# Decoder block on eight cores: the first query group and kv projected by halves of the tokens, Wqkv split on two engines, x and Wqkv loaded in long rows

## The diff under test

x and Wqkv are each loaded by two transfers in place of four, with x, w and d laid out by the host so that a partition's row is contiguous. The small loads behind them are issued after the first half of Wqkv has landed. Of the four low parts of Wqkv, GpSimd forms the even ones and VectorE the odd ones. The first q group and kv are computed as one step of TensorE, the left half of the tokens for both first and then the right half, in two banks. The list ORDER is a new one for the whole kernel; its first five lines are shown.

```diff
-ln1_stats.0 ln1_stats.1 ln1_norm.0 ln1_stats.2 ln1_stats.3 fill.10 ln1_norm.1 split_wqkv.0 ln1_norm.2 turn1.0
-fill.12 turn1.1 split_wqkv.1 fill.13 split_wqkv.2 ln1_norm.3 split_wqkv.3 fill.1 turn1.2 fill.3 turn1.3
-fill.26 q.0 q.1 kv q.2 v q.3 max.0.2 max.0.0 split.0 max.0.1 fill.3 max.0.3 max.1.5 max.1.0 rows.0 max.1.4
-...
+fill.4 ln1_stats.0 fill.10 ln1_stats.1 ln1_norm.0 ln1_stats.2 ln1_stats.3 split_wqkv.0 ln1_norm.1 split_wqkv.1
+ln1_norm.2 split_wqkv.2 ln1_norm.3 turn1.0 fill.26 fill.1 fill.18 turn1.1 fill.2 turn1.2 turn1.3 split_wqkv.3
+fill.7 q.0 q.1 fill.7 kv q.2 q.3 v max.0.2 max.0.0 max.0.3 max.0.1 max.2.4 max.1.0 rows.0 max.1.6 max.1.7
+max.1.4 max.1.2 fill.9 max.1.5 max.1.3 split.0 max.1.1 scores.0.0 scores.0.1 max.2.1 split_wo.0 max.2.8
+values.0.0 split_wo.1 rows.1 max.2.10 max.2.2 max.2.5 scores.0.2 values.0.1 bias max.2.6 max.2.3 max.2.0
+...
@@ sync
-            for tt in range(TT):
-                sp.dma_start(x1[:, tt, :], ap["x"][tt * P:(tt + 1) * P, :]).then_inc(x_loaded[tt], 16)
-            for k in range(KT):
-                sp.dma_start(wqkv_raw[:, k, :], ap["wqkv"][:, k, :]).then_inc(wqkv_loaded[k], 16)
+            for half in range(2):
+                tiles = slice(TT // 2 * half, TT // 2 * (half + 1))
+                sp.dma_start(x1[:, tiles, :], ap["x"][:, tiles, :]).then_inc(x_loaded[half], 16)
+            for half in range(2):
+                rows = slice(KT // 2 * half, KT // 2 * (half + 1))
+                sp.dma_start(wqkv_raw[:, rows, :], ap["wqkv"][:, rows, :]).then_inc(wqkv_loaded[half], 16)
+            sp.wait_ge(wqkv_loaded[0], 16)
             sp.dma_start(mask_raw[:, :, :], ap["consts"][:, 1:3, :]).then_inc(masks_loaded, 16)
@@ gpsimd
             def split_wqkv(k):
+                if k % 2:
+                    return
                 pool.wait_ge(wqkv_hi, k + 1)
@@ scalar
             def split_wqkv(k):
-                act.wait_ge(wqkv_loaded[k], 16)
+                act.wait_ge(wqkv_loaded[k * 2 // KT], 16)
@@ tensor
-            def kv():
-                ps = ring.claim(pe, ("kv",), (k_lo, 1), (v_bias, 1))
+            def first_group():
+                q_ps_, kv_ps_ = ring.claim(pe, ("q", 0), (q_lo, GROUP)), ring.claim(pe, ("kv",), (k_lo, 1), (v_bias, 1))
+                for half in range(2):
+                    cols = slice(half * T // 2, (half + 1) * T // 2)
+                    pe.wait_ge(xT_lo, TT // 2 * (half + 1))
+                    for k in range(KT):
+                        pe.wait_ge((wqkv_lo, wqkv_lo_too)[k % 2], k // 2 + 1)
+                        begin, end = half == 0 and k == 0, half == 1 and k == KT - 1
+                        mm = three(q_ps_[:, cols], wqkv_h[:, k, 0:P], wqkv_l[:, k, 0:P], hT_h[:, k, cols], hT_l[:, k, cols], begin, end)
+                        if end:
+                            mm.then_inc(q_ps, 1)
+                        mm = three(kv_ps_[0:2 * HD, cols], wqkv_h[:, k, D:QKV], wqkv_l[:, k, D:QKV], hT_h[:, k, cols], hT_l[:, k, cols],
+                                   begin, end)
+                mm.then_inc(kv_ps, 1)
+
+            def q(e):
+                if e == 0:
+                    first_group()
+                    return
@@ vector
+            def split_wqkv(k):
+                if k % 2 == 0:
+                    return
+                dve.wait_ge(wqkv_hi, k + 1)
+                dve.tensor_tensor(wqkv_l[:, k, :], wqkv_raw[:, k, :], wqkv_h[:, k, :].bitcast(F32), ALU.subtract).then_inc(wqkv_lo_too, 1)
```

More of the change, by code:

```diff
@@ L68 @@
 ORDER = [tuple(int(part) if part.isdigit() else part for part in step.split(".")) for step in """
-ln1_stats.0 ln1_stats.1 ln1_norm.0 ln1_stats.2 ln1_stats.3 fill.10 ln1_norm.1 split_wqkv.0 ln1_norm.2 turn1.0
-fill.12 turn1.1 split_wqkv.1 fill.13 split_wqkv.2 ln1_norm.3 split_wqkv.3 fill.1 turn1.2 fill.3 turn1.3
-fill.26 q.0 q.1 kv q.2 v q.3 max.0.2 max.0.0 split.0 max.0.1 fill.3 max.0.3 max.1.5 max.1.0 rows.0 max.1.4
-max.1.6 max.1.7 max.1.2 max.1.3 max.1.1 max.2.5 scores.0.0 max.2.1 scores.0.1 max.2.3 rows.1 values.0.0
@@ L73 @@
[L73 to L97, removed]
@@ L98 @@
-main.8 low.8 split.10 down.7 main.9 low.9 hidden.8 hidden.9 down.8 main.10 low.10 hidden.10 yd store.0 down.9
-down.10 store.1 rank.0 rank.1
+fill.4 ln1_stats.0 fill.10 ln1_stats.1 ln1_norm.0 ln1_stats.2 ln1_stats.3 split_wqkv.0 ln1_norm.1 split_wqkv.1
+ln1_norm.2 split_wqkv.2 ln1_norm.3 turn1.0 fill.26 fill.1 fill.18 turn1.1 fill.2 turn1.2 turn1.3 split_wqkv.3
+fill.7 q.0 q.1 fill.7 kv q.2 q.3 v max.0.2 max.0.0 max.0.3 max.0.1 max.2.4 max.1.0 rows.0 max.1.6 max.1.7
+max.1.4 max.1.2 fill.9 max.1.5 max.1.3 split.0 max.1.1 scores.0.0 scores.0.1 max.2.1 split_wo.0 max.2.8
@@ new lines @@
+values.0.0 split_wo.1 rows.1 max.2.10 max.2.2 max.2.5 scores.0.2 values.0.1 bias max.2.6 max.2.3 max.2.0
+max.2.7 values.0.2 scores.0.3 sums.0.0 split_wo.2 scores.1.0 max.2.13 max.2.11 values.0.3 max.2.12 scores.1.1
+max.3.6 max.2.14 scores.1.2 context.0.0 max.2.9 sums.0.1 max.2.15 max.3.1 values.1.0 context.0.1
+split_context.0.0 scores.1.3 scores.1.4 sums.1.0 scores.1.5 values.1.1 values.1.2 rows.2 values.1.3 max.3.10
+split_context.0.1 split_wo.3 context.1.0 max.3.0 split_context.1.0 values.1.4 scores.1.6 max.3.4 ln2_stats.0
@@ new lines @@
+max.3.2 out.0 scores.1.7 max.3.7 values.1.5 scores.2.0 mlp_load values.1.6 values.1.7 ln2_norm.0 sums.1.1
+split_small values.2.0 scores.2.1 max.3.9 context.1.1 split_context.1.1 max.3.8 xmax.0 max.3.15 turn2.0
+scores.2.2 values.2.1 turned2.0 scores.2.3 max.3.5 max.3.12 values.2.2 max.3.3 scores.2.4 max.3.13 scores.2.5
+max.3.11 scores.2.6 scores.2.7 max.3.14 out.1 values.2.3 values.2.4 values.2.5 ln2_stats.1 rows.3 ln2_norm.1
+values.2.6 scores.2.8 scores.2.9 sums.2.0 values.2.7 context.2.0 xmax.1 values.2.8 scores.2.10 sums.2.1
@@ new lines @@
+context.2.1 scores.2.11 turn2.1 scores.3.0 split_context.2.0 wmax_of.0 scores.3.1 scores.3.2 turned2.1
+scores.3.3 values.2.9 values.2.10 values.2.11 split_context.2.1 values.3.0 values.3.1 values.3.2 wmax_of.1
+scores.3.4 scores.3.5 scores.3.6 turned_w.0 out.2 turn_w.0 scores.3.7 turn_w.1 turned_w.1 turn_w.2 ln2_stats.2
+values.3.3 values.3.4 wmax_of.2 turn_w.3 scores.3.8 values.3.5 ln2_norm.2 turned_w.2 scores.3.9 scores.3.10
+wmax_of.3 values.3.6 turned_w.3 sums.3.0 values.3.7 values.3.8 values.3.9 turn2.2 scores.3.11 scores.3.12
@@ new lines @@
+values.3.10 scores.3.13 context.3.0 scores.3.14 values.3.11 values.3.12 load.1 values.3.13 scores.3.15
+values.3.14 split_context.3.0 turned2.2 values.3.15 xmax.2 sums.3.1 turn_d.0 turn_d.2 context.3.1 dmax_of.0
+dmax_of.2 split_context.3.1 out.3 fill.17 load.2 turn2.3 wmax ln2_stats.3 ln2_norm.3 load.3 xmax.3 fill.13
+load.4 s_rows.0 fill.4 amax.0 s_cols.0 q_rows.0 turned_d.0 xp split.1 fill.8 turned_d.2 split.2 fill.11
+rowmax.0 turned2.3 fill.25 fill.2 load.5 quantise.0 w_rows.0 product split.3 undo.0 undo.1 fill.15 load.6
@@ new lines @@
+fill.3 turn_a.0 undo.2 turn_a.2 undo.3 gated_a.0 gated_a.2 turned_a.0 s_rows.1 turned_a.2 amax.1 s_cols.1
+q_rows.1 rowmax.1 w_rows.1 quantise.1 product2 undo2 fill.60 ln3_stats.0 ln3_stats.1 ln3_norm.0 ln3_norm.1
+turn3.0 turn3.1 fill.7 fill.3 split.4 fill.16 low_in router main.0 logits load.9 split.5 main.1 split.6 route
+main.2 load.10 w_turn main.3 y low.0 hidden.0 low.1 low.2 hidden.1 low.3 hidden.2 main.4 hidden.3 low.4
+split.7 down.0 main.5 down.1 hidden.4 low.5 down.2 split.8 hidden.5 down.3 main.6 low.6 main.7 store.0 main.8
@@ L100 @@
+hidden.6 down.4 down.5 split.9 split.10 main.9 down.6 low.7 low.8 hidden.7 hidden.8 main.10 low.9 low.10
+down.7 store.1 hidden.9 hidden.10 down.8 yd down.9 down.10 rank.0 rank.1
 """.split()]
@@ L143, in program @@
 def program(nc, ap, out):
-    def rows_of(a):
-        return a.rearrange("(a p) d -> p a d", p=P)
     with ExitStack() as ctx:
@@ L265, in bank @@
             return got if len(got) > 1 else got[0]
-        x_loaded, ident_loaded, masks_loaded = [sig(f"x_loaded{tt}") for tt in range(TT)], sig("ident_loaded"), sig("masks_loaded")
-        vec_loaded, wqkv_loaded, wo_loaded, small_loaded = sig("vec_loaded"), [sig(f"wqkv_loaded{k}") for k in range(KT)], sig("wo_loaded"), sig("small_loaded")
+        x_loaded, ident_loaded, masks_loaded = [sig(f"x_loaded{half}") for half in range(2)], sig("ident_loaded"), sig("masks_loaded")
+        vec_loaded, wqkv_loaded, wo_loaded, small_loaded = sig("vec_loaded"), [sig(f"wqkv_loaded{half}") for half in range(2)], sig("wo_loaded"), sig("small_loaded")
         w_loaded, d_loaded, xp_loaded = sig("w_loaded"), sig("d_loaded"), sig("xp_loaded")
@@ L277, in program @@
         xT_ps, xT_hi, xT_lo, wqkv_hi, wqkv_lo = sig("xT_ps"), sig("xT_hi"), sig("xT_lo"), sig("wqkv_hi"), sig("wqkv_lo")
+        wqkv_lo_too = sig("wqkv_lo_too")
         kv_ps, k_hi, k_lo, v_bias = sig("kv_ps"), sig("k_hi"), sig("k_lo"), sig("v_bias")
@@ L392, in mlp_load @@
                 sp.wait_ge(q_ps, KT)
-                sp.dma_start(w_raw[:, :, :], rows_of(ap["w"])).then_inc(w_loaded, 16)
```

(22 more changed lines are left out.)

## The program it belongs to

```python
def reference(x, fside, ctx_1024, ...):          # x: 4 x 512 x 512
    x = x + attn(layernorm(x), Wqkv_w, Wqkv_b, out_w, out_b)      # 16 query heads of 32, one k and one v head, causal
    x = x + smooth_quant_mlp(layernorm(x), fside, ctx_1024)       # int8-like, gate/up 512 -> 2 x 256, down 256 -> 512
    x = x + moe_lora_ffn(layernorm(x), W_router, W_gate, W_up, W_down, ...)   # 512 -> 1376 -> 512, top 2 of 8 LoRA experts
    return x

def attn(x, Wqkv_w, Wqkv_b, out_w, out_b):
    qkv = einsum('bsd,ed->bse', x, Wqkv_w) + Wqkv_b               # 512 columns of q, 32 of k, 32 of v
    scores = einsum('bqhd,bkd->bhqk', q, k) / sqrt(32)            # masked, softmax over k
    return einsum('bsd,ed->bse', softmax(scores) @ v, out_w) + out_b
```

## The kernel as it stood

| | |
|---|---|
| median of three runs | 232.46 us |
| the profiled execution's own time | 233.75 us |
| its span on the slowest core | 232.0 us |
| spans of the eight cores | 228.0 to 232.0 us |
| TensorE busy | 190.8 us (82%) |
| VectorE busy | 149.2 us (64%) |
| ScalarE busy | 110.4 us (48%) |
| GpSimd busy | 87.4 us (38%) |
| DMA | 20.24 MB, mean 87 GB/s |

### One profiled run, no edit

One profiled execution on the slowest core, in us unless ns is written; L12 is line 12 of the kernel. 1 busy time (PEld: TensorE's weight loads), 2 busy tenths in 40 slices (PEclk: granted clock), 3 DMA queues, 4 the chain that ended last, 5 costly groups with the idle time before them and its releaser, 6 DMA issues.

```text
span 232.0 us, 4294 instructions; the slowest of 8 cores (228.0 to 232.0 us)
## 1 busy us (share of the span) xinstructions
PE 190.8 (82%) x1686; PEld 156.5 (67%) x1686; DVE 149.2 (64%) x311; ACT 110.4 (48%) x225; POOL 87.4 (38%) x98
## 2 busy tenths in 40 slices
PE   0959968999999999999532933397898999999993
PEld 0847747978777768766322712276798998999971
DVE  2732887899879454645559998778267565656233
ACT  3253989164445568676290244011656456436110
POOL 3770002749520721102199190002849653245000
PEclk9997995599999999999955796558999999999997
DMA  6998420000079300004896000004000036000002
GB/s 150 272 285 258 102 45 1 3 6 1 6 211 309 130 6 3 3 3 152 298 297 281 4 0 0 0 0 170 20 0 3 0 126 228 25 0 3 0 0 90
DMA packets 6503, 20.24 MB, mean 87 GB/s; under 512 B 1388, under 2 KB 2476, under 8 KB 4852
## 3 DMA queue, kind: packets, MB, share of 16 engines
q1 hardware_dynamic: 6340, 19.92, 27.5%
q10 hardware_dynamic: 144, 0.07, 0.1%
HBM read 18.05 MB, written 0.52 MB: 80 GB/s over the span
## 4 chain that ended last, share of the span: by engine, by line
PE 64%; DVE 22%; DMA 4%; issue 3%; ACT 2%; POOL 2%; SPq 1%; DVEq 0%; POOLq 0%
PE banks L669 11%; PE banks L671 10%; PE banks L670 10%; PE banks L759 8%; PE banks L724 6%; PE banks L744 5%; DMA wqkv_raw<-wqkv 4%; PE banks L721 3%; PE banks L742 2%; DVE qst L1003 2%; PE banks L933 1%; DVE tmp_w L1131 1%; DVE xn L1131 1%; PE banks L934 1%; DVE wqT L1140 1%
## 5 line engine op out<-in xcount | busy, mean ns | idle before, releaser
L487 POOL TENSOR_TENSOR low<-raw,high 128x512 fp32r<-128x512 f32 x22 | 30.4, 1401 | 49.7 <-ACT high L608 49.5
L542 ACT ACTIVATE probs<-banks 128x512 f32<-128x512 f32 x40 | 22.7, 595 | 20.9 <-PE banks L744 17.1
L1015 DVE TENSOR_REDUCE negm<-banks 128x1 f32<-128x384 f32 (+3 forms) x44 | 25.9, 635 | 4.2 <-PE banks L724 4.0
L669 PE MATMUL banks<-xT_h,high 128*128 128x256 f32 x88 | 25.1, 285 | 0.0
L670 PE MATMUL banks<-xT_l,high 128*128 128x256 f32 x88 | 24.8, 281 | 0.0
L671 PE MATMUL banks<-xT_h,low 128*128 128x256 f32 x88 | 24.7, 281 | 0.0
L853 PE MATMUL banks<-ident_bf 128*128 128x128 bf16 x183 | 16.7, 264 | 5.3 <-ACT mask_r L499 5.3
L724 PE MATMUL banks<-kst,qst 97*128 97x128 f32 (+3 forms) x64 | 20.1, 401 | 0.0
L853 PEld LDWEIGHTS banks<-ident_bf 128*128 128x128 bf16 x183 | 15.5, 124 | 6.3 <-DMA cst<-consts 5.2
L608 ACT ACTIVATE high<-raw 128x512 fp32r<-128x512 f32 (+1 forms) x33 | 19.0, 640 | 0.1
L669 PEld LDWEIGHTS banks<-xT_h,high 128*128 128x128 f32 x88 | 16.5, 188 | 0.5 <-DVE hd L1237 0.2
(11 more groups left out here) (211 smaller groups left out, 474.2 us busy)
## 6 DMA issues: line engine op xcount, KB each, us to landing
raw<-ffn SPq DMA_DIRECT2D x11, 1060.0 KB, 8.9
wqkv_raw<-wqkv SPq DMA_DIRECT2D x4, 288.0 KB, 9.5
x<-x SPq DMA_DIRECT2D x4, 256.0 KB, 4.3
wo_raw<-wo SPq DMA_DIRECT2D x1, 1024.0 KB, 9.0
w_raw<-w SPq DMA_DIRECT2D x1, 1024.0 KB, 7.2
qst<-qst SPq DMA_DIRECT2D x3, 256.0 KB, 2.9
ga_raw<-ga SPq DMA_DIRECT2D x1, 512.0 KB
d_raw<-d SPq DMA_DIRECT2D x1, 512.0 KB, 10.0
```

The lines of the kernel that those rows point to most:

```text
L487: pool.tensor_tensor(low[i][:, a:b], raw[i][:, a:b], high[i][:, a:b].bitcast(F32), ALU.subtract).then_inc(lo_ready, 1)
L542: act.activation(probs[:, (n - 1) % PROBS, :, :], bank("scores", qt, u).rearrange("p (h q) -> p h q", q=P), ACT.Exp, scale=SCALE).then_inc ...
L669: pe.matmul(to, w_hi, m_hi, start=start, stop=False, skip_group_check=True)
L1015: dve.tensor_reduce(negm[:, qt, h0:h0 + heads], bank("max", qt, u)[:, 0:heads * n].rearrange("p (h n) -> p h n", n=n), AX.X, ALU.max, nega ...
```

## Expected

The start was taken as bound by a chain, not TensorE's total work; q.0 ending 2.8 us earlier and 0.6 us less ScalarE waiting, with later re-ordering counted as nothing, gave 229.1 us, range 226.6 to 231.8.

## On the chip

The kernel now needs 1.4% more time.

The change made the kernel slower: 235.77 us (median of four runs) against 232.28 us, ratio 1.0136, 95% interval 1.0097 to 1.0176. The profiled execution took 235.37 us, its span on the slowest core is 233.6 us.

What follows compares the result with a forecast made beforehand.

Steps and rivals of the forecast that it cites:

- The bound is a chain through the first eviction: Kernel start: Wqkv rounding, x slices and low parts delay q.0; ScalarE then evicts almost without gap until the first max.
- q.0's end at 21.15 us as the time to beat: First q group in the kernel before: q.0 ends at 21.15 us, the start from which the gain was counted.
- The 2.8 us of gain: End of q.0: near 18.4 us in place of 21.15, passed on to the first max and through the following TensorE work.
- the predicted 18.4 us: End of q.0 in the changed kernel, after operands ready near 13 us and a group of 5.7 us.
- Operands of the first group ready near 13 us: Before the first matmuls: Wqkv's last half lands at 10.5 to 11 us, first half's operands ready near 13 us.
- The group takes 5.7 us in all: First TensorE group: q.0 and kv by halves, 48 matmuls of 256 columns every 0.118 us, 5.7 us.
- Moving v behind q.3 takes 0.6 us away: Evictions after q.0: the new place of v removes the 0.6 us in which ScalarE waited for q.3.
- The way to slower: half clock in the first group: TensorE idles first, 48 matmuls take 11.4 us, q.0 ends near 24 us, kernel about 235.5 us; chance of slower 0.08.

## Afterwards

### Why the prediction was wrong

The main cause: kv's matmuls were moved ahead of the first eviction of q, and from that eviction on ScalarE's chain of evictions sets when the max steps may start. In all ten kernels that were profiled the first max comes 14.4 to 14.9 us behind it on the median core, however late it is. q.0 alone took 12 matmuls of 512 columns; the new group takes 48 of 256 columns, one every 0.118 us, and 21 of kv's 24 stand ahead of q.0's last: 2.5 us. From the first matmul to the first eviction it is 5.5 us on the median core (16.75 to 22.30) in place of 3.05 (16.00 to 19.05). In the kernel before, the group alone made the time 1.76% longer, with a wait of TensorE for v in it that the changed kernel does not have; in the changed kernel, kv put back behind q.1 took 0.87%, 2.0 us, off the 1.36%, 3.2 us, that the change costs, and in two other pairs of kernels (with four transfers each for x and Wqkv, and with another order of the first steps) 1.5 us each. The loads cost too: x and Wqkv in two long transfers, with the small loads held and w and d in long rows, made the kernel before 0.6%, 1.4 us, slower. But four transfers put back into the changed kernel gained nothing (ratio 1.0162), so how much of its own loss the loads make is not shown. The group and the loads, each alone in the kernel before, cost more together than the whole change; that the new order and VectorE's share of the splitting give the rest back is only argued. The order from the first max on, alone, changed nothing (1.0017, interval 0.9991 to 1.0042).

Point by point:

- *The bound is a chain through the first eviction, and what q.0's end gains or loses, the first max does too.* Right: q.0's eviction came 3.25 us later, the first max 3.45 us, and the end 2.75 us.
- *q.0's end at 21.15 us as the time to beat.* This step failed. That is the slowest core, which ran part of q.0 at half clock in the profiled execution (233.75 us, 1.3 us above the median of 232.46). The median core evicts at 19.05 us. The 2.8 us of gain were counted from a number that six of eight cores did not have; from 19.05 even the predicted 18.4 us would have been worth only 0.65 us.
- *Operands of the first group ready near 13 us.* This step failed by 3.75 us, the largest miss: the first q matmul came at 16.75, later than the 16.00 of the kernel before. x landed at 6.65 in place of 4.45, since VectorE must now wait for 512 KB and not for 256 KB. On core 0 Wqkv's second half was there only near 12.2 us, not 10.5 to 11. And the sum took each engine's operations by their times alone, not the order of their lists: VectorE had an odd low part of Wqkv and two normalisings ahead of x's first low part, and on core 0 these had to wait for GpSimd's low parts and took 1.50 and 2.07 us, not 0.75 and 0.97. What a better order would gain stays open: with the normalisings put ahead of the splits the first low part of x came 1.65 us earlier, but small matmuls then held TensorE and the time stayed (1.0128).
- *The group takes 5.7 us in all.* Right, 5.5 us to the first eviction. But the prediction set this against a q.0 at half clock, and so missed that it is 2.5 us more than q.0 needs at full clock.
- *Moving v behind q.3 takes 0.6 us away.* Not seen: from the first eviction to the first max it was 14.45 us before and 14.65 after. The first max needs q.2, and ScalarE's wait for q.3 (0.62 us, up to 33.04 on core 4) comes behind q.2's evictions, off that path.
- *The way to slower: half clock in the first group.* It did not happen, the granted clock was 1.00 from 16 to 31 us. The time came out on that side by another way, and that the 235.5 us given for this way lie near the measured 235.77 is luck. With four transfers in place of two, half clock did come, on three of eight cores.

### What to carry to other kernels

Before a matmul is moved ahead, ask which engine's chain starts from the result that it now delays: a group that shares operands with the first result is free for TensorE's total and can still cost its whole length if that first result is what starts the evictions. Read the start of a multi-core kernel on several cores, not only on the slowest one: its rows may hold a disturbance (here a half clock) that the others don't have, and a gain counted from it is a gain only if the change removes the disturbance. And time the operands through each engine's list in order, with what runs beside it, and not as a sum of operations.

### What the runs showed of the hardware

VectorE and GpSimd took turns, a whole instruction at a time, but not in all operations. The low part of a quarter of Wqkv took VectorE 0.75 us alone. Where GpSimd was in the middle of another when it began, it took 1.50 to 1.63 us in the changed kernel and ended 0.61 us behind GpSimd's on all three such cores (core 0: GpSimd 11.49 to 12.90 us, VectorE 12.01 to 13.51): it waited, rather than ran slowly. Where VectorE began first, on core 2, it took its 0.76 us, and GpSimd's took 1.78 in place of 1.40. A normalising took 0.54 us alone and 1.53 to 1.70 us beside a low part of GpSimd, ending 0.28 us behind it where GpSimd had begun first. The low part of x, with one operand in PSUM, took 0.69 us even in the middle of GpSimd's low parts. Core 0, kernel before:

```profile
11.87 4.33 POOL L451 TENSOR_TENSOR wqkv_l<-wqkv_raw,wqkv_h 128x576 fp32r<-128x576 f32 x3 [0.18 <-ACT wqkv_h L503]
13.87 0.69 DVE L989 TENSOR_TENSOR hT_l<-banks,hT_h 128x512 fp32r<-128x512 f32 x1 [0.31 <-ACT hT_h L507]
```

The Trainium skill's page "SBUF — State Buffer", section "Who interferes with whom", says this of the port that the two share: "A DVE instruction with two SBUF inputs contends with a GpSimd instruction that reads SBUF", and with at most one input there, outside the 2-port modes, it does not. The trace agrees for the two kinds of low part, 1.50 against 0.75 us and 0.69 us undisturbed. The normalising reads one large tensor from SBUF and was held all the same; in which mode it ran no run here shows.

With four transfers for each tensor and the small loads held, Wqkv's first quarter was split at 8.4 to 9.3 us on one core of each neighbouring pair (0 and 1, 2 and 3, 4 and 5, 6 and 7) and at 11.2 to 11.7 us on the other. In the kernel before, with four transfers and the small loads not held, it was 9.2 to 10.0 us on all cores; in the changed kernel, with two, it was 9.2 to 11.0 us, with at most 1.4 us between neighbours. The Trainium skill's page "HBM Reference", section "Specifications (TRN2)", says that the two cores of a domain share its bandwidth. Why one of the two is served first, and whether that sharing is the reason, no run here shows.
